# Place one-hots moved to GpSimd in a one-pass graph layer, gate loads reordered, last two normalisations in one stage

### What is the reference?

```python
# layer 0: attention over the edges of each (destination, relation)
att = (q[dst] * k_r[etype, src]).sum(-1) * rel_pri[etype] / sqrt_dk
seg = dst * r + etype
ex = jnp.exp(att - segment_max(att, seg)[seg])
alpha = ex / segment_sum(ex, seg)[seg]
hmsg = segment_sum(alpha[..., None] * v_r[etype, src], seg)
...
# layer 3, and the norm behind it
agg = segment_sum(all_h[src, rel], dst)
out = (agg - mean(agg, axis=0)) * rsqrt(var(agg, axis=0) + 1e-5) * gamma + beta
x = layernorm(x + out, axis=-1, eps=1e-5)
```

### What does the change do?

GpSimd makes `hotT` with one comparison of the place row with the partition's number, after the gathers of the same group; it waits there for the place row and for the expansion two groups earlier, which frees the buffer. ScalarE's two passes and their semaphores go. The gates of block p are issued behind the place load of group 1 of that block. `norm_columns` and the last `norm_rows` become `last_norms`: GpSimd adds beta to the residual and then the scaled sums, VectorE takes mean and variance with `bn_stats` and `bn_aggr`, and ScalarE normalises each tile in one Identity activation.

```diff
@@ -902,7 +902,6 @@
         got = sb("got", [P, RING, 2 * D + 1])
         place = sb("place", [P, 2, GW * P])
         hotT = sb("hotT", [P, 2, GW, P])
-        minus = sb("minus", [P, 1])
         es = sb("es", [P, H, HB])
         gt = sb("gt", [P, 2, GROW])
         lows = sb("lows", [1, 2, 2, P])
@@ -939,9 +938,9 @@
         s_got = [sem(f"got{g}") for g in range(2 * PER)]
         s_place = [sem(f"place{g}") for g in range(2)]
         s_gates = [sem(f"gates{g}") for g in range(2)]
-        s_ch, s_prep, s_zero = sem("ch"), sem("prep"), sem("zero")
-        s_away, s_hotT, s_expanded, s_product, s_es, s_apart, s_hot, s_first = (
-            sem(n) for n in ("away", "hotT_s", "expanded", "product", "es_s", "apart", "hot_s", "first"))
+        s_ch, s_zero = sem("ch"), sem("zero")
+        s_hotT, s_expanded, s_product, s_es, s_apart, s_hot, s_first = (
+            sem(n) for n in ("hotT_s", "expanded", "product", "es_s", "apart", "hot_s", "first"))
         s_turned, s_f1, s_e1, s_c1, s_b1, s_z, s_x, s_g1, s_e2, s_c2, s_b2, s_g2, s_ln, s_h1, s_e3, s_c3, s_b3 = (
             sem(n) for n in ("turned", "f1", "e1", "c1", "b1", "z_s", "x_s", "g1", "e2", "c2", "b2", "g2", "ln", "h1", "e3", "c3", "b3"))
         s_zz, s_zt, s_w, s_old, s_f, s_fc, s_open = (sem(n) for n in ("zz", "zt", "w_s", "old_s", "f_s", "fc_s", "open_s"))
@@ -971,6 +970,12 @@
                     pool.indirect_dma_start(got[:, slot(g) + q, 0:2 * D], None, k.kv_table,
                                             bass.IndirectOffsetOnAxis(ap=k.pair_step[:, s:s + 1], axis=0))\
                         .then_inc(s_got[g % (2 * PER)], 16)
+                pool.wait_ge(s_place[g % 2], (g // 2 + 1) * 16)
+                if g >= 2:
+
+                    pool.wait_ge(s_expanded, 2 * (g - 1))
+                nc.gpsimd.tensor_scalar(hotT[:, g % 2, :, :], place[:, g % 2, :].rearrange("p (q n) -> p q n", n=P),
+                                        k.part[:, 0:1], None, ALU.is_equal).then_inc(s_hotT, 1)
 
         @block.sync
         def _(sp):
@@ -998,22 +1003,12 @@
                 sp.dma_start(q_rows[:, c * CH:(c + 1) * CH, :], rows[:, c * CH:(c + 1) * CH, :]).then_inc(s_q[c], 16)
             for g in range(2, groups):
                 load(g)
-                if g % PER == 2 and g // PER + 1 < HBLOCKS:
-                    gates(g // PER + 1)
+                if g % PER == 1:
+                    gates(g // PER)
 
         @block.scalar
         def _(act):
             A = nc.scalar.activation
-
-            def one_hot(g):
-                act.wait_ge(s_place[g % 2], (g // 2 + 1) * 16)
-                A(place[:, g % 2, :], place[:, g % 2, :], ACT.Abs, bias=minus[:, 0:1]).then_inc(s_away, 1)
-                act.wait_ge(s_away, g + 1)
-                if g >= 2:
-
-                    act.wait_ge(s_expanded, 2 * (g - 1))
-                A(hotT[:, g % 2, :, :], place[:, g % 2, :].rearrange("p (q n) -> p q n", n=P), ACT.Relu,
-                  bias=1.0, scale=-1.0).then_inc(s_hotT, 1)
 
             def hot(g):
 
@@ -1036,16 +1031,9 @@
                 A(got[:, first:first + HB, 2 * D], k.seg_last[:, p * HB:(p + 1) * HB], ACT.Copy)
                 A(open_[:, p % 2, :], k.seg_open[:, p * HB:(p + 1) * HB], ACT.Copy).then_inc(s_open, 1)
 
-            act.wait_ge(s_prep, 1)
-            one_hot(0)
-            one_hot(1)
             for b in range(-1, HBLOCKS):
                 p = b + 1
                 has = p < HBLOCKS
-                following = [g for g in ((p + 1) * PER, (p + 1) * PER + 1) if g < groups]
-                if has:
-                    one_hot(p * PER + 2)
-                    one_hot(p * PER + 3)
                 if b >= 0:
                     hot(b * PER + 3)
                 if has:
@@ -1053,14 +1041,10 @@
                     act.wait_ge(s_z, p + 1)
                     A(xa[:], z[:], ACT.Exp).then_inc(s_x, 1)
                     hot(p * PER + 1)
-                    for g in following[0:1]:
-                        one_hot(g)
                     act.wait_ge(s_g2, p + 1)
                     A(two[:], two[:], ACT.Ln).then_inc(s_ln, 1)
                     hot(p * PER + 2)
                     marks(p)
-                    for g in following[1:2]:
-                        one_hot(g)
                     act.wait_ge(s_zt, p + 1)
                     if b >= 0:
 
@@ -1183,7 +1167,6 @@
             registers = [v.alloc_register(f"hp_window{q}") for q in range(GW)]
             opened = [v.alloc_register("hp_opened")]
 
-            v.tensor_scalar(minus[:], k.part[:], -1.0, None, ALU.mult).then_inc(s_prep, 1)
             v.memset(k.acc[:], 0.0).then_inc(s_zero, 1)
             v.memset(through[:], -BIG)
             v.memset(endb[:], -BIG)
@@ -2804,78 +2787,132 @@
 
 
 
-def norm_columns(nc, k):
...
+def last_norms(nc, k):
+
     full = N // P
+    acc = k.acc[:, :, 0:D]
+    x = k.x_now[:]
     with ExitStack() as ctx:
...
+        sb = lambda n, s, d=fp32: ctx.enter_context(nc.sbuf_tensor("ln_" + n, s, d))
+        sem = lambda n: k.semaphore("ln_" + n)
         square = sb("square", [P, 2, CH, D])
         both = sb("both", [P, 2, D])
         mean = sb("mean", [P, D])
         factor = sb("factor", [P, D])
...
+        eps_col = sb("eps", [P, 2])
+        stats = sb("stats", [P, 2, CH, 6])
+        pair = sb("pair", [P, T, 2])
+        root = sb("root", [P, T])
+        shift = sb("shift", [P, T])
+        ps = ctx.enter_context(nc.psum_tensor("ln_ps", [P, 2, 512], fp32))
+        s_scale, s_ch, s_sum, s_centred, s_square, s_squares, s_root, s_eps, s_beta, s_scaled, s_whole = (
+            sem(n) for n in ("scale", "ch", "sum", "centred", "square_s", "squares", "root_s", "epss", "beta", "scaled", "whole"))
+        s_stats, s_pair, s_rows, s_inverse, s_shift, s_done, s_out = (
+            sem(n) for n in ("stats_s", "pair_s", "rows", "inverse", "shift_s", "done", "out"))
         block = ctx.enter_context(nc.Block())
+        wide = lambda a: a.unsqueeze(1).to_broadcast([P, CH, D])
+        chunk = lambda c: slice(c * CH, (c + 1) * CH)
 
         @block.sync
         def _(sp):
...
+            for m, a in enumerate((k.L3_gamma, k.L3_beta)):
+                sp.dma_start(both[:, m, :], a.partition_broadcast(P)).then_inc(s_scale, 16)
+            for c in range(CHUNKS):
+                sp.wait_ge(s_done, c + 1)
+                lo, hi = c * CH, min((c + 1) * CH, full)
+                sp.dma_start(k.out[lo * P:hi * P, :].rearrange("(t p) d -> p t d", p=P), x[:, lo:hi, :]).then_inc(s_out, 16)
+            sp.dma_start(k.out[full * P:N, :], x[0:N - full * P, full, :]).then_inc(s_out, 16)
+            sp.wait_ge(s_out, 16 * (CHUNKS + 1))
+
+        @block.gpsimd
+        def _(pool):
+            pool.wait_ge(s_scale, 32)
+            for c in range(CHUNKS):
+                pool.tensor_tensor(x[:, chunk(c), :], x[:, chunk(c), :], wide(both[:, 1, :]), ALU.add).then_inc(s_beta, 1)
+            for c in range(CHUNKS):
+                pool.wait_ge(s_beta, c + 1)
+                pool.wait_ge(s_scaled, c + 1)
+                pool.tensor_tensor(x[:, chunk(c), :], x[:, chunk(c), :], acc[:, chunk(c), :], ALU.add).then_inc(s_whole, 1)
 
         @block.tensor
         def _(pe):
             def add(o, view, t):
...
                 rows = N - full * P if t == full else P
                 return nc.tensor.matmul(o, k.ones[0:rows, :], view[0:rows, :], start=(t == 0), stop=(t == T - 1))
 
             for t in range(T):
                 ins = add(ps[:, 0, 0:D], acc[:, t, :], t)
             ins.then_inc(s_sum, 1)
...
+            for c in range(CHUNKS):
                 pe.wait_ge(s_square, c + 1)
...
+                for i in range(CH):
+                    ins = add(ps[:, 1, 0:D], square[:, c % 2, i, :], c * CH + i)
                 ins.then_inc(s_squares, 1)
 
         @block.scalar
         def _(act):
...
+            A = nc.scalar.activation
+            for c in range(CHUNKS):
                 act.wait_ge(s_centred, c + 1)
                 if c >= 2:
 
                     act.wait_ge(s_squares, c - 1)
...
+                A(square[:, c % 2, :, :], acc[:, chunk(c), :], ACT.Square).then_inc(s_square, 1)
+            act.wait_ge(s_squares, CHUNKS)
             act.wait_ge(s_eps, 1)
...
+            A(factor[:], ps[:, 1, 0:D], ACT.Sqrt, bias=eps_col[:, 0:1], scale=1.0 / N).then_inc(s_root, 1)
+            for c in range(CHUNKS + 1):
+                if c < CHUNKS:
+                    act.wait_ge(s_pair, c + 1)
+                    A(root[:, chunk(c)], pair[:, chunk(c), 1], ACT.Sqrt, bias=eps_col[:, 1:2]).then_inc(s_rows, 1)
+                if c:
+                    act.wait_ge(s_shift, c)
+                    for t in range((c - 1) * CH, c * CH):
+                        ins = A(x[:, t, :], x[:, t, :], ACT.Identity, bias=shift[:, t:t + 1], scale=root[:, t:t + 1])
+                    ins.then_inc(s_done, 1)
 
         @block.vector
         def _(dve):
             v = nc.vector
             link = chained(dve, s_ch)
```

(69 more changed lines are left out.)

### Where does the old version spend its time?

The page is one execution under the profiler, slowest core; times in us unless marked ns, Lnnn a source line. Parts: engine busy times, 40 slices in busy tenths (PEclk is TensorE's granted clock), DMA queues, the critical chain, the costliest instruction groups (busy, mean ns, idle before and its releaser), DMA issues. The chain is left out here.

```text
span 9201.4 us, 118394 instructions
## 1 busy us (share of the span) xinstructions
PE 6642.2 (72%) x26625; PEld 4220.4 (46%) x26625; DVE 5128.2 (56%) x11302; ACT 3720.1 (40%) x8884; POOL 4817.0 (52%) x4954
## 2 busy tenths in 40 slices
PE   1799967777777778547777677775688888855553
PEld 0355533443444345335555455553566663433432
DVE  6322226677777775656666666667555554233335
ACT  0111114444444441235555355553466663333331
POOL 0677743333333330057777277773477770277771
PEclk6899988888898889867777777777899999977776
DMA  0333344444444441155555455553444443333331
GB/s 12 97 127 122 124 146 119 136 134 133 135 140 133 135 124 44 60 147 154 153 152 145 125 150 155 152 154 104 120 131 131 131 125 128 136 105 105 105 105 55
DMA packets 619005, 1123.79 MB, mean 122 GB/s; under 512 B 248838, under 2 KB 365007, under 8 KB 606047
## 3 DMA queue, kind: packets, MB, share of 16 engines
q0 software_dynamic: 251328, 663.04, 25.7%
q1 hardware_dynamic: 353151, 446.27, 15.2%
q10 hardware_dynamic: 14112, 9.64, 0.5%
HBM read 922.45 MB, written 196.02 MB: 122 GB/s over the span
## 5 line engine op out<-in xcount | busy, mean ns | idle before, releaser
L1927 POOL DMA_INDIRECT ga_got<-h_table,src_at x1664 | 1689.0, 1015 | 1201.2 <-POOLq L1802 546.8
L971 POOL DMA_INDIRECT hp_got<-kv_table,pair_step x832 | 801.3, 963 | 1387.5 <-PE hp_ps_u L1127 1093.4
L2064 PE MATMUL ga_ps_sum<-ga_got,ga_hot 128*128 128x264 f32 x3328 | 1125.0, 487 | 58.5 <-DVE ga_got L2139 29.2
L1350 POOL DMA_INDIRECT ag_got<-kr_table,pair_step x832 | 786.8, 946 | 657.0 <-SPq L1327 403.9
L2676 POOL DMA_INDIRECT ml_got<-p_table,ml_at x832 | 786.9, 946 | 478.5 <-issue 254.3
L1382 PE MATMUL ag_sum<-ag_got,ag_hot 128*128 128x256 f32 x1664 | 598.0, 522 | 454.9 <-DMA ag_got<-kr_table,pair_step 454.9
L483 POOL DMA_INDIRECT sorted_rows<-step_w x782 | 749.8, 959 | 238.8 <-issue 238.8
L2064 PEld LDWEIGHTS ga_ps_sum<-ga_got,ga_hot 128*128 128x128 f32 x3328 | 726.2, 236 | 275.5 <-issue 85.2
L2158 DVE TENSOR_TENSOR acc<-acc,ga_ps_sum 128x264 f32 x1664 | 705.9, 424 | 256.5 <-PE ga_ps_sum L2064 137.3
L1097 PE MATMUL hp_ps_q<-hp_q_rows,hp_hotT 128*128 x1664 | 502.7, 455 | 367.1 <-ACT hp_hotT L1015 345.6
L1418 DVE TENSOR_TENSOR acc<-acc,ag_sum 128x256 f32 x832 | 350.7, 422 | 684.2 <-PE ag_sum L1382 639.8
(11 more groups left out here) (444 smaller groups left out, 11904.9 us busy)
## 6 DMA issues: line engine op xcount, KB each, us to landing
ga_place<-place_ext SPq DMA_DIRECT2D x416, 256.0 KB
kv_table<-acc SPq DMA_DIRECT2D x49, 2048.0 KB, 7.4
hp_place<-place_ext SPq DMA_DIRECT2D x208, 256.0 KB, 4.0
kr_table<-rp_p_out SPq DMA_DIRECT2D x49, 1024.0 KB, 3.8
ga_got<-h_table,src_at POOLq DMA_INDIRECT x1664, 2.8
ml_attr<-in_edge_attr SPq DMA_DIRECT2D x832, 32.0 KB
hp_got<-kv_table,pair_step POOLq DMA_INDIRECT x832, 3.7
ml_got<-p_table,ml_at POOLq DMA_INDIRECT x832
```

What stands on the lines that cost most here:

```text
L971: pool.indirect_dma_start(got[:, slot(g) + q, 0:2 * D], None, k.kv_table, bass.IndirectOffsetOnAxis(ap=k.pair_step[:, s:s + 1], axis=0))\
L1350: pool.indirect_dma_start(got[:, kk % WAYS, q, 0:table_row], None, table, bass.IndirectOffsetOnAxis(ap=numbers[:, s:s + 1], axis=0)).then_ ...
L1927: pool.indirect_dma_start(got[:, slot(g) + q, :], None, k.h_table, bass.IndirectOffsetOnAxis(ap=k.src_at[:, s:s + 1], axis=0))\
L2064: mm(p_sum[:, q, 0:HROW], hot[:, g % 4, q, :], got[:, slot(g) + q, :], start=True, stop=True)\
```

### How long did it take before?

| what | value |
|---|---|
| time, median of 3 | 9200.1 us (9193.08 to 9202.51) |
| the profiled execution | 9203.24 us, of which the span on the core 9201.4 us |
| mean granted TensorE clock | 0.839 |
| busy: PE, DVE, POOL, ACT | 72%, 56%, 52%, 40% of the span |
| expansion matmuls of `hgt_pass` (L1097) | 1345.6 to 3434.7 us |
| last layer's sums end, column norm begins | about 9035 us |

### Did it help?

Change in run time: -2.8%.

The changed kernel took 8939.3 us (median of 4, 8929.03 to 8958.52) beside 9196.6 us: ratio 0.9723, 95% interval 0.9702 to 0.9743. The forecast was 8868 us in a range of 8800 to 8970. The trace of the changed kernel is that of its shortest execution (8929.03 us, 10 us under the median). In the two traces (spans 9201.4 and 8927.2 us) the 274 us lie as follows.

The account below looks back on a forecast made before the run. The prediction took the one-pass layer's place-row stall, and afterwards GpSimd's own order, to bind, with VectorE alone in the tail: 9200 - 285 (stall) - 47 (tail) = 8868 us, range 8800 to 8970.

Parts of the forecast that it names:

- The main cause: One-pass layer: each of 52 blocks stalls once, its last place row queued behind gate loads; TensorE idles 345.6 us.
- The step that failed: One-pass layer: removing the stall of the last place row saves 5.5 us per block, times 52, about 285 us.
- ScalarE's freed time: One-pass layer: shortens the chain by a few tenths of a us more per block, set against slower VectorE work.
- What binds afterwards: One-pass layer: GpSimd's own order, the last group's gathers behind a one-hot needing the block's first expansion, landing about 2633.3.
- GpSimd's comparison: One-hot made on GpSimd in the one-pass layer: about 1 us, estimated from ScalarE's 0.72 us on the same shape.
- the forecast of its start: VectorE's last multiply in the block shown: starts at about 2633 instead of 2638.31, removing VectorE's whole idle time.
- The tail: Last normalisations: VectorE's 101 us alone become 42 us plus about 12 us to fill and drain, saving about 47 us.

### Why was the prediction right, and where it was wrong?

**The main cause, as forecast in kind: a place row stuck behind gate loads.** Once per block the last place row stood in SyncE's queue behind nine gate loads; TensorE waited 345.6 us in all for the one-hot made from it, and VectorE for the expansion. With the gate loads moved alone that wait was 26.9 us and the kernel took 9050.0 us, 141 us less. With the one-hots moved to GpSimd alone the wait stayed (352.6 us) and the kernel took 9234.0 us, 43 us more.

**The step that failed: the gain was put down to the stall alone, at 5.5 us per block or 285 us, with no term for TensorE's clock.** The layer gained 243.2 us, 4.7 us per block. The gate loads moved alone gave only 149 of it (2089.1 to 1939.7 us): in that kernel the clock fell to 0.50, which is 1.2 GHz, for some 13 us in nearly every block, after TensorE had idled 1.83 us in one piece waiting for the block's scores, and the mean over the layer was 0.82 (0.87 before). Four unused matmuls put into that wait, and nothing else, brought the layer to 1781.6 us at a mean of 0.94, which is 307 us less than before. So with the clock kept up, moving the gate loads is worth about what was forecast for the stall; what the prediction lacked is that the clock can take half of it back.

The other 94 us of the gain come with the one-hots on GpSimd, and mostly, as far as the runs show, by way of order: they hold the last expansion back by about 2 us, so the idle time falls in two pieces of 2.15 and 0.65 us, and the mean clock is 0.95. One added wait on TensorE that gives two such pieces (2.17 and 0.65 us), with the one-hots still on ScalarE, gave 0.96 and 1801.7 us, 287 us less than before. ScalarE's freed time counts for less: with two passes over a constant tile put back on ScalarE wherever it had made a one-hot, the kernel took 15 us more by the medians, and the layer 37 us more in the traces, at a clock of 0.92. The prediction set that gain off against slower VectorE work; VectorE's busy time in the layer did grow by 37 us (1473.75 to 1510.36). The Trainium skill, "TensorE: Matmul & The Clock Gate", Part 1, says that the array's clock has two states and is set by how busy the array has lately been; the levels 1.00 and 0.50 in these traces agree with the two states.

**What binds afterwards was named wrongly.** The prediction took GpSimd's comparison at 1 us and let the landing of the last gathers bind VectorE's last multiply, some 11.4 us after the block's first expansion starts. The comparison took 1.6 us; in the block shown two of them, with the four gathers of the last group between, held TensorE's last expansion (139.3 us of waits in the layer), and the multiply waited for that expansion and not for a gather. It came after 11.67 us, so the forecast of its start was close by luck. At nearly the same clock (0.95 and 0.96) the one-hots are dearer on GpSimd: 1845.9 us in the layer, against 1801.7 us with the gate loads moved, the one-hots on ScalarE and the added wait. That kernel with the new tail as well was not run; by the sum of the parts it would take about 8854 us (an estimate: 8897.7 less the 44 us of the tail).

**A term was missing: the stages behind the layer lost 21.3 us.** They are unchanged, but each of their 3,328 gathers took some 7 ns more (953 instead of 946 ns), which makes about 23 us. Why is open.

**The tail came as forecast: 47 us, measured 49.** VectorE's work of 101 us became seven rounds, in the steady part of 6.06 us each (6.02 were forecast): one pass of 2.01 us, seven `bn_stats` in 2.37 us, the aggregates, and a last step, the shift, which takes 0.17 us once GpSimd is done but 1.11 us beside GpSimd's add, where it ends with that add. From the finished factor to the end it is 59.5 us instead of 112.7, which is 53 us less. Ahead of the factor 4.2 us are given back, and no term stood for them: GpSimd's adds of beta run beside VectorE's centring (timeline of the changed kernel, windows 8834:8837, 8839:8842 and 8887:8891.4):

```profile
8833.15 3.96 POOL L2831 TENSOR_TENSOR x_now<-x_now,ln_both 128x1792 f32<-128x1792 f32 x1
8833.98 5.01 DVE L2882 TENSOR_TENSOR acc<-acc,ln_mean 128x1792 f32<-128x1792 f32 x1
8837.07 5.76 POOL L2831 TENSOR_TENSOR x_now<-x_now,ln_both 128x1792 f32<-128x1792 f32 x1
8838.91 5.79 DVE L2882 TENSOR_TENSOR acc<-acc,ln_mean 128x1792 f32<-128x1792 f32 x1
...
8887.46 3.96 POOL L2835 TENSOR_TENSOR x_now<-x_now,acc 128x1792 f32<-128x1792 f32 x1 [2.10 <-DVE acc L2911]
...
8890.34 1.11 DVE L2905 SCALAR_TENSOR_TENSOR ln_shift<-ln_pair,ln_root 128x7 f32<-128x7 f32 x1
```

Alone such a pass of VectorE takes 2.01 us; here it ends about 1.9 us after GpSimd's add does. The Trainium skill, "SBUF — State Buffer", "Who interferes with whom", says that a VectorE instruction with both inputs in SBUF contends with a GpSimd one that reads SBUF, and that the later one waits; the 5.01 and 5.79 us agree.

That the total, 71 us above the likeliest value, still lies in the range is partly luck: the missing terms cancelled in part. The gate loads alone gave 136 us less than the 285 taken for them, the one-hots on GpSimd gave 94 of that back, mostly by way of the clock, and the stages behind the layer took 21.

### What carries over to other kernels?

When a stall goes, look at where TensorE's idle time lies afterwards, and read the granted clock of the stage beside the waits: here the removed stall alone was worth 149 us of the layer, and 138 us more came from one added wait that moved part of the remaining idle time ahead of the last expansion. Loads with a guard of their own (a wait ahead of them) belong where the guard has long been met, not in front of loads that a consumer is about to need. Two parts of a change can be worth more or less together than apart (here -141, +43 and -44 us alone, and the three together -257 us), so take them apart before crediting either.

### What did the runs show of the hardware that was not expected?

- With the gate loads moved alone, TensorE idled 1.83 us in one piece for a block's scores, and its clock spent 690 of the layer's 1,940 us at the lower level. With the whole change it idled 2.15 and 0.65 us, and the clock spent 201 of 1,846 us there; with the gate loads moved and the one wait added, 2.17 and 0.65 us, and 136 of 1,802. So the length of the longest of these waits does not decide it, and two pieces do not keep the clock up in every block. Which feature of the order does was not tried further.
- In four of the kernels without comparisons on GpSimd in the layer (before, gate loads moved alone, new tail alone, gate loads and the added wait) the later gathers of `ml_got` and `ag_got` took 945 to 946 ns, and with the gate loads and the unused matmuls 947 to 948. In the three with comparisons (one-hots alone, whole change, whole change with ScalarE's passes put back) they took 953 to 954 ns, and the stages between layer and tail 21 to 26 us longer than before; in the other runs these stages lay between 14 us less and 1 us more than before. That the comparisons are the cause is not shown: with the one-hots alone the gathers of `sorted_rows`, which run ahead of the layer, were slower too, 968 ns against 958 to 960 in the other traces.
